# Mixture-of-experts stages that add up expert results by one-hot matmuls instead of a scatter, with gate and up as three rounded products

## What was changed

- The experts' results are no longer scattered and read back. Each slot's result is scaled by its rows' routing weights and split in two float32r parts (ScalarE the high one, VectorE the rest), and TensorE multiplies both parts by a one-hot matrix of slot row against token (`spread`, made by VectorE per slot), adding all slots up in two PSUM banks. At the end the sums are copied, transposed and added to x.
- Gate and up are computed from float32r parts of x and of the weights, as high times high, high times low and low times high, each with 352 columns. The weights are split once (ScalarE in the first stage, VectorE in `f1`'s routing), x in every slot.
- Hidden values and x share one turning bank and one copy. The steps of the loop are put at other distances.
- In the routing: the ranks come from a scan and two matmuls in place of a chain of them, the row masks are made four at a time, a second table holds the weights, and there are fewer filler matmuls. Zeroing of the padded tiles moves from GpSimd to ScalarE.
- Softmax attention: the value products are issued for two pairs of key blocks together, with four pairs of probability buffers in place of two.

```diff
--- before.py
+++ after.py
+    def zero_by_scalar(self, done):
+
+        one = self.c.ident[:, 0:1]
         for pads in self.k_pad:
             for pad in pads:
-                self.nc.gpsimd.memset(pad[:].bitcast(F32), 0.0).then_inc(done, 1)
-        half = TILES // 2
-        for a in (0, half):
-            self.nc.gpsimd.memset(self.v_all[:, a:a + half], 0.0).then_inc(done, 1)
+                self.nc.scalar.activation(pad[:], one.broadcast_to([P, N]), ACT.Copy, scale=0.0).then_inc(done, 1)
+        for t in range(TILES):
+            rows = self.v_all[:, t].rearrange("p h r -> p (h r)")
+            self.nc.scalar.activation(rows, one.broadcast_to([P, NB * STRIP]), ACT.Copy, scale=0.0).then_inc(done, 1)
...
+            for n in range(W_CHUNKS):
+                sp.dma_start(c.w_in[:, w_chunk(n)], io["w_in"][:, w_chunk(n)]).then_inc(w_here[n], 16)
...
+            for tiles, codes in c.token_codes.items():
+                for t in range(tiles):
+                    nc.gpsimd.tensor_scalar(codes[:, t * P:(t + 1) * P], c.pack_r["minus_iota"], -float(tiles), float(t + 1),
+                                            ALU.mult, ALU.add).then_inc(zeroed, 1)
...
+                nc.scalar.activation(c.w_high[:, at], c.w_in[:, at], ACT.Copy).then_inc(w_high, 1)
...
-    WARM_RANK, WARM_TABLE, WARM_GATHER = 2, 2, 3
+    WARM_RANK, WARM_TABLE, WARM_GATHER = 1, 2, 1
+    PITCH = T + 2
+    GROUP = 4
+    W_PARTS = (0, 3, 4, 5, E)
+
+    XT_LEAD, HID_LAG, DOWN_LAG, SUM_LAG = 2, 1, 2, 3
+    SUM_RING = 3
+    SUM_COLS = HALF * P
+    SUMS = 2
+    STEPS = range(-XT_LEAD, S + SUM_LAG)
...
-            sp.wait_ge(scattered, 16 * S)
-            for u, (lo, hi) in enumerate(HALVES):
-                sp.dma_start(y_in[u][:], y_table[:, :, lo:hi, :]).then_inc(y_here[u], 16)
...
-            def scatter(j):
-                pool.wait_ge(y_copied, j + 1)
-                nc.gpsimd.indirect_dma_start(y_rows, bass.IndirectOffsetOnAxis(ap=y_index[:, j:j + 1].bitcast(U32), axis=0),
-                                             y_slot[:, j, :], None).then_inc(scattered, 16)
...
-            def copy_xt(j):
-                act.wait_ge(xt_ready, j + 1)
-                if j >= 2:
-
-                    act.wait_ge(up_ready, j - 1)
-                nc.scalar.activation(xt[j % 2][:], p_x[:, 0:P], ACT.Copy).then_inc(xt_copied, 1)
-
-            copy_xt(0)
-            for j in range(S + 2):
-                if j < S:
-                    act.wait_ge(gate_ready, j + 1)
-                    if j >= HID_RING:
-
-                        act.wait_ge(hid_t_ready, j - HID_RING + 1)
+            if first:
+                padded.zero_by_scalar(pads_zeroed)
+
+            for j in STEPS:
+                if 0 <= j < S:
+                    act.wait_ge(both_ready, j + 1)
                     nc.scalar.activation(hid[j % HID_RING][:, 0:HID], p_gate[j % 2][:, 0:HID], ACT.Silu).then_inc(silu_done, 1)
-                if j + 1 < S:
-                    copy_xt(j + 1)
-                if j >= 2:
-                    act.wait_ge(y_ready, j - 1)
-                    nc.scalar.activation(y_slot[:, j - 2, :], p_y[:, 0:D], ACT.Copy).then_inc(y_copied, 1)
+                x = j + XT_LEAD
+                if x < S:
+                    act.wait_ge(turn_copied, turned_at(j))
+                    nc.scalar.activation(x_parts[x % 3][:, 0, :], turned[j % 3][:, HID_PAD:], ACT.Copy).then_inc(x_high, 1)
+                done = j - DOWN_LAG
+                if 0 <= done < S:
+                    if done == 0:
+                        act.wait_ge(weight_at_ready, 1)
+                    act.wait_ge(y_ready, done + 1)
+                    if done >= SUM_RING:
+                        act.wait_ge(summed, done - SUM_RING + 1)
+                    nc.scalar.activation(y_parts[done % SUM_RING][:, 0, :], p_y, ACT.Copy,
+                                         scale=weight_at[:, done:done + 1]).then_inc(high_done, 1)
+            act.wait_ge(summed, S)
+            nc.scalar.activation(y_sum[0][:], sum_half(0), ACT.Copy).then_inc(sum_copied[0], 1)
...
+            def split_weights(n):
+                for e in range(*W_PARTS[n:n + 2]):
+                    nc.vector.tensor_tensor(c.w_in[:, e].bitcast(F32R), c.w_in[:, e], c.w_high[:, e].bitcast(F32), ALU.subtract).then_inc(w_low, 1)
...
+                split_weights(0)
...
-            nc.vector.tensor_tensor(chosen[:], onehot[:, :, 0, :], onehot[:, :, 1, :], ALU.add).then_inc(chosen_ready, 1)
-
+            then(nc.vector.tensor_tensor(chosen[:, :, 1:T + 1].rearrange("p e t -> p t e"), onehot[:, :, 0, :], onehot[:, :, 1, :], ALU.add))
+            nc.vector.tensor_tensor_scan(running[:].rearrange("p e t -> p (e t)"), keep[:].rearrange("p e t -> p (e t)"),
+                                         chosen[:].bitcast(F32).rearrange("p e t -> p (e t)"), 0.0, ALU.mult, ALU.add).then_inc(chosen_ready, 1)
+            weights = best[:, :, 0:TOP]
+            high, low = (weight_parts[:, n, :].rearrange("p (t k) -> p t k", k=TOP) for n in range(2))
+            then(nc.vector.tensor_copy(high, weights))
+            own.did(nc.vector.tensor_tensor(low, weights, high.bitcast(F32), ALU.subtract))
+            if first:
+                split_weights(1)
...
-            for n in range(ITEMS):
-                nc.vector.tensor_scalar(at_row[:, n, :], c.pack_r["minus_iota"], low[:, n:n + 1], None, ALU.is_equal).then_inc(item_ready, 1)
+            for n in range(0, ITEMS, GROUP):
+                nc.vector.tensor_tensor(at_row[:, n:n + GROUP, :], c.pack_r["minus_iota"].unsqueeze(1).broadcast_to([P, GROUP, P]),
+                                        low[:, n:n + GROUP].unsqueeze(2).broadcast_to([P, GROUP, P]), ALU.is_equal).then_inc(item_ready, 1)
+            for n in range(2):
+                nc.vector.tensor_tensor(slot_weight[:, :, n, :], in_slot[:],
+                                        weight_parts[:, n, :].bitcast(F32).unsqueeze(2).broadcast_to([P, ITEMS, CODES]),
+                                        ALU.mult).then_inc(weights_ready, 1)
+            if first:
+                split_weights(2)
 
             dve.wait_ge(table_ready, 1)
-            then(nc.vector.scalar_tensor_tensor(out=unused[:], in0=p_table[:, 0:CODES], scalar=0.0, in1=spare, op0=ALU.is_equal, op1=ALU.mult))
-            then(nc.vector.scalar_tensor_tensor(out=y_index[:], in0=p_table[:, 0:CODES], scalar=-1.0, in1=unused[:], op0=ALU.add, op1=ALU.add))
-            nc.vector.tensor_scalar(x_index[:], y_index[:], T * P - 1, None, ALU.bitwise_and).then_inc(index_ready, 1)
+            nc.vector.tensor_copy(x_index[:], p_table[:, 0:CODES]).then_inc(index_ready, 1)
             then(nc.vector.tensor_tensor(ended[:], bases[0:1, 1:E].unsqueeze(1).broadcast_to([1, S, E - 1]),
                                          c.pack_r["slot_at"][0:1, 0:S].unsqueeze(2).broadcast_to([1, S, E - 1]), ALU.is_le))
             then(nc.vector.tensor_reduce(experts_over[:], ended[:], axis=AX_X, op=ALU.add))
             nc.vector.tensor_copy(expert[:], experts_over[:]).then_inc(expert_ready, 1)
-
-            for j in range(S + 1):
-                if j < S:
+            own.did(nc.vector.tensor_copy(token_at[:], p_table[:, 0:CODES]))
+            dve.wait_ge(weight_table_ready, 1)
+            then(nc.vector.tensor_copy(weight_at[:], p_weight[:, 0:CODES]))
+            nc.vector.tensor_tensor(weight_at[:], weight_at[:], p_weight[:, CODES:2 * CODES], ALU.add).then_inc(weight_at_ready, 1)
+            dve.wait_ge(weight_at_ready, 1)
+            if first:
+                split_weights(3)
+
+            for j in STEPS:
+                nxt = j - 1
+                if 0 <= nxt < S:
+                    if nxt >= SUM_RING:
+                        dve.wait_ge(summed, nxt - SUM_RING + 1)
+                    nc.vector.tensor_scalar(spread[nxt % SUM_RING][:], token_codes[:], token_at[:, nxt:nxt + 1], None,
+                                            ALU.is_equal).then_inc(spread_done, 1)
+                hidden, x = turns(j)
+                if hidden or x:
+                    dve.wait_ge(turn_ready, turned_at(j))
+                    at = slice(0 if hidden else HID_PAD, HID_PAD + P if x else HID_PAD)
+                    nc.vector.tensor_copy(turned[j % 3][:, at], p_turn[:, at]).then_inc(turn_copied, 1)
+                if 0 <= j < S:
                     dve.wait_ge(silu_done, j + 1)
-                    dve.wait_ge(up_ready, j + 1)
                     h = hid[j % HID_RING][:, 0:HID]
                     nc.vector.tensor_tensor(h, h, p_up[j % 2][:, 0:HID], ALU.mult).then_inc(mult_done, 1)
-                if j >= 1:
-                    dve.wait_ge(hid_t_ready, j)
-                    if j >= 3:
-
-                        dve.wait_ge(y_ready, j - 2)
-                    nc.vector.tensor_copy(hid_t[(j - 1) % 2][:], p_hid[(j - 1) % 2][:, 0:HID_PAD]).then_inc(hid_t_copied, 1)
-
+                if x:
+                    nxt = j + XT_LEAD
```

(204 more changed lines are left out.)

53 lines of the change are left out of this document (28 added, 25 removed).

## The program it belongs to

```python
x = x + _L0_attn_a_ref(_layernorm(x), ...)      # linear attention, 8 heads, no softmax
x = x + _L0_ffn_ref(_layernorm(x), Wg, W1, W2, W3)
x = x + _L0_attn_b_ref(_layernorm(x), ...)      # softmax attention, 16 heads of 8
x = x + _L0_ffn_ref(_layernorm(x), Wg, W1, W2, W3)

def _L0_ffn_ref(x, Wg, W1, W2, W3):
    scores = xt @ Wg.T
    topk_scores, topk_idx = jax.lax.top_k(scores, TOP_K)
    gate = jax.nn.silu(jnp.einsum('td,ehd->teh', xt, W1))
    up = jnp.einsum('td,ehd->teh', xt, W2)
    y = jnp.einsum('teh,edh->ted', gate * up, W3)
    w = jnp.einsum('tke,tk->te', onehot, topk_scores)
    out = jnp.einsum('te,ted->td', w, y)
```

## Baseline

| what | us |
|---|---|
| measured, 3 runs | 355.58 (352.5 to 357.06) |
| profiled execution: own time | 354.54 |
| profiled execution: span of its slowest core (core 4) | 352.7 |
| spans of the cores | 324.2 to 352.7 |
| PE busy, DVE busy, ACT busy, POOL busy | 287.0, 185.4, 142.5, 100.1 |
| `f1`: first gate matmul to last copy of a slot's result | 54.6 to 127.6 |
| `f1`: first and last of the additions to x | 135.8 to 141.3 |
| `f2`: first gate matmul to last copy of a slot's result | 295.3 to 340.5 |
| 175 to 300, mostly softmax attention: PE busy of 125 us | 120.15 |

### One profiled run, no edit

How to read it: one execution, slowest core, us unless ns; L and a number is a source line. 1 busy time by engine, 2 the same in 40 slices (tenths; PEclk the granted TensorE clock), 3 DMA queues, 4 the chain that set the end, 5 groups by cost and what they waited for, 6 DMA issues and landing times. The chain is left out here.

```text
span 352.7 us, 5248 instructions; the slowest of 8 cores (324.2 to 352.7 us)
## 1 busy us (share of the span) xinstructions
PE 287.0 (81%) x1714; PEld 194.3 (55%) x1714; DVE 185.4 (53%) x493; ACT 142.5 (40%) x317; POOL 100.1 (28%) x109
## 2 busy tenths in 40 slices
PE   7489988959788830687999999999999797987960
PEld 3366554647566620344766666676666553756650
DVE  6637552323233315488888778888831451422322
ACT  1103203323233320479657757766677301322320
POOL 9300025655646430107101102000000006464450
PEclk9788869998989985599899999999999858998995
DMA  7960101111101013002000200200000001110113
GB/s 189 330 239 21 41 7 45 39 38 38 47 30 46 30 40 109 2 0 45 16 2 2 59 2 0 62 2 1 2 2 1 31 1 37 37 46 30 39 36 92
DMA packets 6713, 16.19 MB, mean 46 GB/s; under 512 B 1760, under 2 KB 2912, under 8 KB 6688
## 3 DMA queue, kind: packets, MB, share of 16 engines
q1 hardware_dynamic: 4256, 10.88, 10.4%
q0 software_dynamic: 2432, 4.99, 4.5%
HBM read 10.75 MB, written 3.54 MB: 41 GB/s over the span
## 5 line engine op out<-in xcount | busy, mean ns | idle before, releaser
L1054 DVE TENSOR_REDUCE s_row_max<-s_bank 128x1 f32<-128x512 f32 x128 | 80.6, 683 | 14.7 <-PE s_bank L1183 14.6
L993 ACT ACTIVATE s_prob<-s_bank 128x512 f32<-128x512 f32 x128 | 69.0, 607 | 31.1 <-PE s_bank L1211 30.4
L726 PE MATMUL f_bank<-w_in,f_xt 128*128 x152 | 57.9, 507 | 15.4 <-ACT f_xt L565 12.1
L651 DVE TENSOR_TENSOR hid<-hid,f_bank 128x352 f32<-128x352 f32 x38 | 19.8, 521 | 80.5 <-PE f_bank L726 51.3
L1211 PE MATMUL s_bank<-s_q_st,k_pad 128*128 128x256 f32 x256 | 56.0, 308 | 0.8 <-ACT s_whole L980 0.6
L533 POOL DMA_INDIRECT f_x_slot<-x_rows,f_x_index x38 | 36.8, 970 | 63.1 <-DVE f_x_index L640 52.1
L1183 PE MATMUL s_bank<-k_pad,s_q_st 128*128 128x512 f32 x128 | 52.7, 426 | 1.9 <-DVE s_row_max L1054 1.5
L1211 PEld LDWEIGHTS s_bank<-s_q_st,k_pad 128*128 128x128 f32 x256 | 43.8, 192 | 18.2 <-ACT s_prob L993 8.5
L538 POOL DMA_INDIRECT y_rows<-f_y_slot,f_y_index x38 | 37.3, 981 | 44.9 <-ACT f_y_slot L579 40.4
L726 PEld LDWEIGHTS f_bank<-w_in,f_xt 128*128 128x128 f32 x152 | 27.4, 200 | 28.8 <-issue 21.5
L742 PE MATMUL f_bank<-w_out,f_hid_t 128*128 x228 | 33.4, 284 | 4.1 <-ACT f_y_slot L579 4.1
(11 more groups left out here) (135 smaller groups left out, 285.5 us busy)
## 6 DMA issues: line engine op xcount, KB each, us to landing
w_in<-in_w_in SPq DMA_DIRECT2D x4, 704.0 KB, 11.0
w_out<-in_w_out SPq DMA_DIRECT2D x2, 768.0 KB, 15.6
k_pad<-s_k_st SPq DMA_DIRECT2D x12, 128.0 KB, 2.4
f_y_in<-y_rows SPq DMA_DIRECT2D x2, 512.0 KB, 6.1
pack_b<-in_pack_b SPq DMA_DIRECT2D x1, 777.0 KB, 18.3
f_x_slot<-x_rows,f_x_index POOLq DMA_INDIRECT x38, 2.5
y_rows<-f_y_slot,f_y_index POOLq DMA_INDIRECT x38
x<-in_x SPq DMA_DIRECT2D x2, 256.0 KB, 4.5
```

The costliest lines, as they stand in the source:

```text
L726: nc.tensor.matmul(bank_of[j % 2][:, 0:HID], xt[j % 2][:], c.w_in[:, bass.ds(e, 1), n, :].rearrange("p a h -> p (a h)"), start=True, stop= ...
L993: nc.scalar.activation(prob[n % (2 * GH)][:].rearrange("p a q -> p (a q)"), e_bank(n)[:], ACT.Exp, scale=SCALE).then_inc(exp_done, 1)
L1054: nc.vector.reduce_max(row_max[u % 2][:, t, h, half:half + 1], p_s[n % RING][:], AX_X).then_inc(max_done, 1)
```

## Timing with the edit

The edit saved 4.9% of the run time.

The changed kernel takes 335.12 us (334.47 to 336.13, 4 runs) against 354.04 us (352.15 to 357.06) for the kernel before, a ratio of 0.951 (95% interval 0.947 to 0.956), so 18.9 us less. The forecast was 8.5 us less. Every kernel here has some executions that are some per cent slower, with a lower granted clock on a few cores; the times are medians over all executions, the ratios and their intervals leave those out.

The account below looks back on a forecast made before the run. The prediction took TensorE as the limit in the experts' loops. Loops plus 10, ends minus 15, routing zero and softmax minus 3.5 us sum to minus 8.5, so 347 us, range 335 to 358.

Parts of the forecast that it names:

- The waits: Both experts' loops: some 14 and 6 us beyond 2.34 a slot and the run-out, partly unseen-queue waits; 8 us expected back.
- The slots: Experts' loops: gate and up 0.26 us less, sum 0.94 or 0.47 more; 15 and 3 us more over all slots.
- The ends: After each loop's last copy: sum, copy, transposes and addition take about 4 us; 6 and 9 us less, minus 15.
- The routing: Ahead of the loops: splitting the weights on VectorE costs about 1.5 us, fewer matmuls give that back; zero.
- The softmax stage: Softmax attention: value products hold TensorE about 1.1 us against 0.89; half of the 32 switches go; minus 3.5 us.
- loops: Both experts' loops together: slots cost 15 and 3 us more, 8 us of waits come back; plus 10.

## Looking back

### Why the prediction was right in direction but sized at half

The main cause of the measured 18.9 us is that the indirect scatters are gone. While GpSimd issued an indirect store of each slot's result beside its indirect gathers, the signals of TensorE on cores 4 to 7 came up to 4.1 us after the modelled end of its instruction, ScalarE and VectorE waited for them, and the slowest core sets the time. With the scatters left out of the old kernel, and nothing of its arithmetic changed (the additions read other rows of the same size), it took 327.22 us. With a plain SyncE store of the same 64 KB in their place it took 328.77 us, ratio 0.938 (0.922 to 0.954), and its first loop went from 73.1 to 56.5 us on those cores. With scatters (of the gathered rows, read by nothing) put into the new kernel it took 348.03 us in place of 335.12. So the rest of the change, taken together, costs more than it gains (335.12 against 328.77 us).

Point by point:

- **The waits: the step that failed.** The prediction saw 20 us beyond the slots' own time in the two loops, laid a part of it on an unseen queue, and expected 8 us of it back because half of the indirect transfers go. All of it came back: 16.4 us in the first loop and 5.5 in the second (73.1 and 44.7 us on cores 4 to 7 against 56.7 and 39.2 on cores 0 to 3, which never had the waits). The waits did not halve with the indirect transfers, they vanished; and the releaser that the profile did not show was no unseen queue but TensorE: all 66 such waits on cores 4 to 7 ended with an update of one of its semaphores. The size of the excess could be read beforehand: cores 0 to 3 ran the same loop with as many transfers in 57 us. The prediction read the slowest core alone.
- **The slots: right.** Three rounded products for gate and up save 0.26 us a slot and the one-hot sum adds 0.94 or 0.47. Forecast 3.0 and 2.55 us a slot, measured 3.0 and 2.56. On cores 0 to 3, where nothing hides it, the loops grew by 13.8 and 3.8 us, against 15 and 3 forecast. By themselves the new loops lose.
- **The ends: right in kind, too large.** Without scatter, read-back and sixteen additions the ends shrank by 6.2 and 5.0 us on cores 4 to 7, 11 in all, against 15 forecast. One part of the difference is a reading: the forecast took a copy at 340.24 us for the last one of the second stage, and the last began at 341.73, so that end held 8.5 us and not 10.
- **The routing: near, cause not tried.** Forecast zero, measured 2.7 us more in the first stage, where VectorE splits the weights and ScalarE zeroes the padded tiles, and 1.4 less in the second.
- **The softmax stage: wrong sign.** Forecast 3.5 us less, from half as many switches between scores and value products. The value products did get 2.9 us cheaper, but the stage as a whole grew: with one pair at a time again it took 133.4 us instead of 136.3. The prediction priced TensorE's time and left out the engine that it feeds. Three banks hold scores for VectorE, which takes 0.68 us for each; while TensorE is busy with two pairs of value products (1.93 us instead of 1.07) VectorE runs dry, and its idle time before these maxima rose from 14.0 to 18.1 us.
- **The first stage: not in the sum.** It fell from 33.1 to 29.2 us. In the old kernel GpSimd zeroed tiles from 0.92 to 11.6 us, and a VectorE operation on 128x4 elements took 6.53 us and ended with it. The two engines in core 4's timeline:

```profile
5.07 6.53 DVE L177 TENSOR_SCALAR n_std<-n_moments 128x4 f32<-128x4 f32 x1
```

```profile
0.92 7.17 POOL L241 MEMSET k_pad<- 128x1024 f32 x8
8.02 3.55 POOL L244 MEMSET v_all<- 128x2048 f32 x2
```

In the new kernel the same operation, with GpSimd idle beside it:

```profile
5.21 0.17 DVE L177 TENSOR_SCALAR n_std<-n_moments 128x4 f32<-128x4 f32 x1
```

All eight cores show it, with 6.0 to 6.9 us before and 0.17 after. With the zeroing put back on GpSimd in the new kernel the stage took 32.7 us and the kernel 339.07 instead of 335.12. The prediction took this move for side work off the path; the row of 6.53 us for so few elements would have shown the price. The Trainium skill, "SBUF — State Buffer", section "Who interferes with whom", says that VectorE and GpSimd share a pair of SBUF ports under an exclusive lock and that a `tensor_scalar` in a two-port mode "fully blocks" while GpSimd holds it. The trace agrees that the small operation ended with the memsets (11.60 and 11.57 us); it also shows it held through several of them, each of about 0.9 or 1.8 us, not through one.

Summed over stages, cores 4 to 7 before against the medians of all cores after: loops −5.1 (forecast +10), ends −11.2 (−15), softmax +1.5 (−3.5), routing +1.3 (0), first stage −3.9 (none), which makes −17.4; the slowest cores differ by 19.4. The errors partly cancelled, and the loops' was the largest, nearly all of it the waits (8 us forecast, 22 measured).

What stays open is why TensorE's signals come late while indirect stores are under way, and why only on cores 4 to 7. It also stays open whether the indirect form or the issue by GpSimd does it, since the plain store changed both. The Trainium skill, "DMA: Bandwidth & Descriptors", section "SWDGE vs HWDGE vs iDMA", says that GpSimd's DMAs have their descriptors made in software and kept in rings in SBUF, while SyncE's are made by hardware. That fits the finding that the way of storing matters and not the bytes (328.77 us with plain stores, 327.22 without any); no run here looks into the rings.

### What to carry to other kernels

Compare all cores before pricing anything: if the same program takes 22 us longer on half of the chip at the same clock, the excess is a cost of its own. Here its removal gave 22 us in the loops, more than the some 17 us that the new loops cost. Where a store beside indirect gathers need not be indirect, try a plain DMA, with the permutation left to the load or to a matmul; here the old kernel with plain stores took 328.77 us and the whole change 335.12, though what a read-back in the right order would add to the former was not measured. When a wait has no visible releaser, ask which semaphore it waits for and when that was updated: here it was the core's own TensorE. And when TensorE's work is regrouped, check that the engine behind it does not run out of banks during the longer run.

### What the runs showed that had not been expected

- Indirect scatters beside indirect gathers hold up the loop on cores 4 to 7 (73.1 us where it takes 56.7) and not on cores 0 to 3: eight of 22 slots on core 4 took 3.5 to 6.3 us instead of 2.34, with updates of TensorE's semaphores recorded up to 4.1 us after its instruction's modelled end. The same bytes by plain DMA do not (56.5 to 56.9 us on all eight).
- Where all rows without a token are gathered from one row of DRAM, the slowest indirect gather of a core lands after 5.2 to 6.9 us; with these rows spread over the table, after 2.6 to 4.2.
- A VectorE operation on 128x4 elements took 6.53 us beside GpSimd's memsets and 0.17 without them. In another kernel with the same memsets it took 0.25 to 4.42 us, depending on the core.
